# Sixteen-head attention on one NeuronCore: negated row maxima as three more contraction rows, and operand parts kept in DRAM in 8 KB pieces

### What is the reference?

```python
def _L0_xattn_ref(q, k, v, Wq, bq, Wk, bk, Wv, bv, Wo, bo):
    HEADS, D_K = 16, 8
    qh, kh, vh = proj(q, Wq, bq), proj(k, Wk, bk), proj(v, Wv, bv)   # (32, 16, 128, 8)
    scores = jnp.einsum('bhqd,bhkd->bhqk', qh, kh) / jnp.sqrt(D_K)
    attn = jax.nn.softmax(scores, axis=-1)
    out = jnp.einsum('bhqk,bhkd->bhqd', attn, vh)
    return out.transpose(0, 2, 1, 3).reshape(bs, -1, 128) @ Wo.T + bo

x = x + jnp.tanh(g_xattn[0]) * _L0_xattn_ref(_layernorm(x), ctx_1024, ctx_1024, ...)
# layer 2: the same with L2_xattn weights
```

### Which lines change?

The negated maxima, once transposed and copied to `negmax_t`, are moved by two small transfers per batch (24 pieces of 256 B each) onto contraction rows 48 to 50 of the query side of `parts_t`; on the key side these rows hold ones. The product with `pick` goes, and the second scores contract over 51 rows, the first over 48. The transpose of the maxima moves from the start of a step to the end of the step before, and ScalarE's copy moves behind the exponential there, followed by the two transfer issues. In DRAM the parts are laid out so that each contraction row of a group is one piece of 8 KB (before: 1 KB pieces); a write takes three transfers in place of one, a spread still six. The clears of `parts_t` (GpSimd, ScalarE) go, and VectorE sets the key side of the three buffers to one at the start. Three weight loads move from ScalarE's queue to SyncE's.

```diff
-    Q_PARTS = (0, 0, 1, 0, 2, 1)
-    K_PARTS = (0, 1, 0, 2, 0, 1)
-    READS = 16 * 2 * len(Q_PARTS)
+    Q_ROWS = ((0, 3, 0, 1), (3, 2, 1, 1), (5, 1, 2, 1))
+    K_ROWS = ((0, 1, 0, 3), (3, 1, 0, 2), (5, 1, 0, 1))
+    READS = 16 * 2 * 2 * len(Q_ROWS)
+    ROWS, SHIFT_ROWS = 48, 51
...
+    def write_parts(self, sp, n, side, parts, written):
+        kept = self.scratch[n, side].rearrange("c a (k r t) -> c r (a k) t", k=self.DK, r=self.PAIRS)
+        for part in range(3):
+            sp.dma_start(kept[part], parts[:, part]).then_inc(written, 16)
+
+    def set_ones(self, eng, i):
+        eng.memset(self.parts_t[i][:, 1], 1.0).then_inc(self.parts_clear[i], 1)
...
     def spread(self, sp, n, side, order):
-        rows = self.scratch[n, side].rearrange("(p i) c t -> i p c t", i=16)
-        for slot, part in enumerate(order):
-            sp.dma_start(self.parts_t[n % 3][slot:128:8, side], rows[:, :, part]).then_inc(self.part_in[n % 3], 16)
+        for a in range(2):
+            lo = 64 * a
+            for slot, copies, part, parts in order:
+                kept = self.scratch[n, side, part:part + parts, a]
+                if copies > 1:
+                    kept = kept.to_broadcast([copies, kept.shape[1]])
+                row = lo + self.DK * slot
+                sp.dma_start(self.parts_t[n % 3][row:row + self.DK * copies * parts, side], kept).then_inc(self.part_in[n % 3], 16)
...
-            sp.dma_start(self.scratch[n, 1], self.k_parts[n % 2][:]).then_inc(self.k_written, 16)
+            self.write_parts(sp, n, 1, self.k_parts[n % 2], self.k_written)
...
@@ scalar
-        n = self.batch(s, self.E_LAG)
-        if n is not None:
-            act.wait_ge(self.neg_turned, n + 1)
-            reach(act, self.e_ready, 2 * n - 2)
-            act.activation(self.negmax_t[n % 2][:], self.ps_neg, ACT.Copy).then_inc(self.neg_taken, 1)
...
         n = self.batch(s, self.E_LAG)
         if n is not None:
             exponentials(n, 0)
+        n = self.batch(s, self.NEG_LAG)
+        if n is not None:
+            act.wait_ge(self.neg_turned, n + 1)
+            act.activation(self.negmax_t[n % 2][:], self.ps_neg, ACT.Copy).then_inc(self.neg_taken, 1)
+            act.wait_ge(self.neg_taken, n + 1)
+            pt, cols = self.parts_t[n // GB % 3], slice(T * (n % GB), T * (n % GB) + T)
+            for lo in (0, 64):
+                act.dma_start(pt[lo + self.ROWS:lo + self.SHIFT_ROWS, 0, :, cols],
+                              self.negmax_t[n % 2][lo:lo + 24]).then_inc(self.neg_in[n % 2], 16)
...
@@ tensor, scores
-                    last = pe.matmul(self.ps_s[:, a, j], pt[lo:lo + 64, 0, p, T * j4:T * j4 + T],
-                                     pt[lo:lo + 64, 1, p, T * j4:T * j4 + T], start=True, stop=True)
+                    last = pe.matmul(self.ps_s[:, a, j], pt[lo:lo + self.ROWS, 0, p, T * j4:T * j4 + T],
+                                     pt[lo:lo + self.ROWS, 1, p, T * j4:T * j4 + T], start=True, stop=True)
...
@@ tensor, shifted
             if half == 0:
-                pe.wait_ge(self.neg_taken, n + 1)
+                pe.wait_ge(self.neg_in[n % 2], 32 * (n // 2 + 1))
             reach(pe, self.probs_ready, 2 * n + half)
             for j in range(4):
-                p = 4 * half + j
                 for a in range(2):
-                    lo = 64 * a
-                    pe.matmul(self.ps_e[:, a, j], pt[lo:lo + 64, 1, p, T * j4:T * j4 + T],
-                              pt[lo:lo + 64, 0, p, T * j4:T * j4 + T], start=True, stop=False)
-                for a in range(2):
-                    lo = 64 * a
-                    last = pe.matmul(self.ps_e[:, a, j], pick[lo:lo + 64, p], neg[lo:lo + 64], start=False, stop=True)
+                    lo, p = 64 * a, 4 * half + j
+                    last = pe.matmul(self.ps_e[:, a, j], pt[lo:lo + self.SHIFT_ROWS, 1, p, T * j4:T * j4 + T],
+                                     pt[lo:lo + self.SHIFT_ROWS, 0, p, T * j4:T * j4 + T], start=True, stop=True)
...
@@ tensor: the transpose into ps_neg moves from the start of the step (E_LAG) to behind scores(n, 1) (NEG_LAG)
...
@@ opening
+                    if 2 <= n < 5:
+                        load(sp, n)
...
-                a0.scalar(act, 0)
-                a0.clear_parts_scalar(act, 1)
-                a0.scalar(act, 1)
-                a0.clear_parts_scalar(act, 2)
-                for s in range(2, a0.STEPS):
+                for s in range(a0.STEPS):
                     a0.scalar(act, s)
-                    if s in (7, 11, 15):
-                        load(act, 2 + (s - 7) // 4)
...
-                a0.clear_parts(pool, 0)
...
+                for i in range(3):
+                    a0.set_ones(dve, i)
                 a0.vector(dve, 0)
...
-        scratch = [nc.dram_tensor(f"scratch{i}", (GROUPS, 2, D, 3, GT), BF16, kind="Internal").ap() for i in range(2)]
+        scratch = [nc.dram_tensor(f"scratch{i}", (GROUPS, 2, 3, 2, 64 * GT), BF16, kind="Internal").ap() for i in range(2)]
```

More of the change, by code:

```diff
@@ L202, in __init__ @@
         self.zeros = sb("zeros", [128, 2, PAIRS])
+        self.neg_in = [sem(f"neg_in{i}") for i in range(2)]
         self.ctx_in = [sem(f"ctx_in{i}") for i in range(3)]
@@ L285, in sync @@
             reach(sp, self.e_ready, 8 * (n - 2))
-            sp.wait_ge(self.k_written, 16 * (n + 1))
-            self.spread(sp, n, 1, self.K_PARTS)
+            sp.wait_ge(self.k_written, 48 * (n + 1))
+            self.spread(sp, n, 1, self.K_ROWS)
             if between is not None:
@@ L290, in sync @@
             sp.wait_ge(self.q_cut, n + 1)
-            sp.dma_start(self.scratch[n, 0], self.q_parts[n % 2][:]).then_inc(self.q_written, 16)
-            sp.wait_ge(self.q_written, 16 * (n + 1))
-            self.spread(sp, n, 0, self.Q_PARTS)
+            self.write_parts(sp, n, 0, self.q_parts[n % 2], self.q_written)
+            sp.wait_ge(self.q_written, 48 * (n + 1))
+            self.spread(sp, n, 0, self.Q_ROWS)
             if n + 2 < GROUPS:
@@ L422, in scalar @@
             act.wait_ge(self.k_made, n + 1)
-            reach(act, self.k_written, 16 * (n - 1))
+            reach(act, self.k_written, 48 * (n - 1))
             act.activation(self.k_parts[n % 2][:, 0], self.flat_a, ACT.Identity, bias=self.w["bk"]).then_inc(self.k_high, 1)
@@ L427, in scalar @@
             act.wait_ge(self.q_made, n + 1)
-            reach(act, self.q_written, 16 * (n - 1))
+            reach(act, self.q_written, 48 * (n - 1))
             act.activation(self.q_parts[n % 2][:, 0], self.flat_a, ACT.Identity, bias=self.w["bq"]).then_inc(self.q_high, 1)
@@ L457, in shifted @@
             j4 = n % GB
-            pt, neg, pick = self.parts_t[n // GB % 3], self.negmax_t[n % 2], g["pick"]
+            pt = self.parts_t[n // GB % 3]
             if half == 0:
-                pe.wait_ge(self.neg_taken, n + 1)
+                pe.wait_ge(self.neg_in[n % 2], 32 * (n // 2 + 1))
             reach(pe, self.probs_ready, 2 * n + half)
             for j in range(4):
-                p = 4 * half + j
                 for a in range(2):
-                    lo = 64 * a
-                    pe.matmul(self.ps_e[:, a, j], pt[lo:lo + 64, 1, p, T * j4:T * j4 + T],
-                              pt[lo:lo + 64, 0, p, T * j4:T * j4 + T], start=True, stop=False)
-                for a in range(2):
-                    lo = 64 * a
-                    last = pe.matmul(self.ps_e[:, a, j], pick[lo:lo + 64, p], neg[lo:lo + 64], start=False, stop=True)
+                    lo, p = 64 * a, 4 * half + j
+                    last = pe.matmul(self.ps_e[:, a, j], pt[lo:lo + self.SHIFT_ROWS, 1, p, T * j4:T * j4 + T],
+                                     pt[lo:lo + self.SHIFT_ROWS, 0, p, T * j4:T * j4 + T], start=True, stop=True)
             last.then_inc(self.e_ready, 1)
@@ L483, in values @@
             last.then_inc(self.pv_done, 1)
[L485 to L491, removed]
         n = self.batch(s, self.PV_LAG)
@@ L528, in tensor @@
             scores(n, 1)
+        n = self.batch(s, self.NEG_LAG)
+        if n is not None:
+            pe.wait_ge(self.negmax_ready, n + 1)
+            reach(pe, self.out_n_ready, n - 2)
+            reach(pe, self.neg_taken, n)
+            pe.transpose(self.ps_neg, self.negmax[n % self.BUFS][:].rearrange("t a r -> t (a r)"),
+                         g["ident_bf"][:]).then_inc(self.neg_turned, 1)
         n = self.group(s, 0)
@@ L1642 @@
     ("wo0", 128), ("wo2", 128), ("bv0", 1), ("bo0", 1), ("bq2", 1), ("bk2", 1), ("bv2", 1), ("bo2", 1),
[1 row of a table removed]
+    ("ob", 1), ("bp", 1), ("fb", 1),
     ("es", 128), ("eg", 1024), ("eu", 1024), ("ed", 1024),
@@ L1653 @@
 PACKED = sum(n for _, n in PACK)
-CUTS = [sum(n for _, n in PACK[:k]) for k in (0, 6, 18, 20, 22, len(PACK))]
+CUTS = [sum(n for _, n in PACK[:k]) for k in (0, 6, 17, 19, 21, len(PACK))]
 def psum_banks(nc, ctx, tag):
@@ L1661, in psum_banks, with opening @@
     return banks
```

(24 more changed lines are left out.)

### What did one profiled run look like?

How to read it: one execution, slowest core, us unless ns; L and a number is a source line. 1 busy time by engine, 2 the same in 40 slices (tenths; PEclk the granted TensorE clock), 3 DMA queues, 4 the chain that set the end, 5 groups by cost and what they waited for, 6 DMA issues and landing times. The chain is left out here.

```text
span 926.0 us, 21040 instructions
## 1 busy us (share of the span) xinstructions
PE 737.1 (80%) x7951; PEld 505.5 (55%) x7952; DVE 611.8 (66%) x1457; ACT 436.3 (47%) x759; POOL 257.8 (28%) x594
## 2 busy tenths in 40 slices
PE   3499999989999999969933434349999995658967
PEld 1256677756666666646722124126677773547856
DVE  3577787856666666546765667346887765975763
ACT  4167666652222222225512863436767764626621
POOL 4676556631000000000000009376555320200000
PEclk9999999999999999979975555558999997979975
DMA  4667443125444433111000000253444300001102
GB/s 138 204 182 214 140 146 133 31 66 120 93 93 90 94 84 80 23 34 46 12 1 0 1 1 0 91 159 103 154 159 135 121 3 1 1 23 41 30 11 79
DMA packets 67776, 72.69 MB, mean 78 GB/s; under 512 B 5008, under 2 KB 54880, under 8 KB 67424
## 3 DMA queue, kind: packets, MB, share of 16 engines
q1 hardware_dynamic: 66960, 67.43, 25.9%
q10 hardware_dynamic: 720, 3.95, 1.2%
HBM read 56.42 MB, written 14.94 MB: 77 GB/s over the span
## 5 line engine op out<-in xcount | busy, mean ns | idle before, releaser
L346 DVE TENSOR_REDUCE a_rowmax<-a_ps_s 128x8 f32<-128x1024 f32 x64 | 78.3, 1223 | 29.2 <-PE a_ps_s L452 27.7
L746 ACT ACTIVATE m_silu<-ps_s 128x512 f32<-128x512 f32 x64 | 38.2, 597 | 118.3 <-PE ps_e L784 117.9
L346 DVE TENSOR_REDUCE a_rowmax<-ps_s 128x8 f32<-128x1024 f32 x64 | 78.1, 1220 | 23.8 <-PE ps_s L452 22.7
L1395 POOL PARTITION_ALL_REDUCE m_peak<-m_in_localmax x1 | 0.4, 377 | 294.9 <-issue 294.9
L703 DVE TENSOR_TENSOR m_prod<-m_silu,ps_e 128x512 f32<-128x512 f32 x64 | 43.8, 685 | 57.0 <-ACT m_silu L746 57.0
L392 ACT ACTIVATE a_probs<-ps_e 128x1024 f32<-128x1024 f32 x64 | 65.6, 1026 | 27.5 <-PE ps_e L470 24.3
L392 ACT ACTIVATE a_probs<-a_ps_e 128x1024 f32<-128x1024 f32 x64 | 65.5, 1023 | 27.2 <-PE a_ps_e L470 23.7
L783 PE MATMUL ps_s<-m_xs,wp 128*128 128x512 f32 x128 | 66.3, 599 | 0.4 <-DVE m_hid L708 0.4
L784 PE MATMUL ps_e<-m_xs,wp 128*128 128x512 f32 x128 | 65.4, 592 | 0.0
L708 DVE TENSOR_TENSOR m_hid<-m_prod,a_parts_t 128x512 f32<-128x512 f32 x64 | 44.3, 692 | 8.4 <-DMA a_parts_t<-combine 1.5
L799 PEld LDWEIGHTS ps_o<-wp,m_hid 128*128 128x128 f32 x256 | 33.6, 192 | 15.3 <-issue 13.6
(11 more groups left out here) (397 smaller groups left out, 1915.3 us busy)
## 6 DMA issues: line engine op xcount, KB each, us to landing
a_parts_t<-scratch SPq DMA_DIRECT2D x192, 128.0 KB, 3.0
a_parts_t<-combine SPq DMA_DIRECT2D x16, 768.0 KB, 10.6
scratch<-a_k_parts SPq DMA_DIRECT2D x16, 384.0 KB, 2.7
scratch<-a_q_parts SPq DMA_DIRECT2D x16, 384.0 KB, 3.2
a_ctx_b<-ctx_t SPq DMA_DIRECT2D x16, 256.0 KB, 3.5
a_parts_t<-combine SPq DMA_DIRECT2D x16, 256.0 KB, 4.0
a_cs<-ctx_t SPq DMA_DIRECT2D x16, 256.0 KB, 2.7
x<-x_in SPq DMA_DIRECT2D x8, 256.0 KB, 4.3
```

The source lines that it names most:

```text
L346: dve.tensor_reduce(self.rowmax[n % self.BUFS][:, :, 4 * half:4 * half + 4], self.ps_s, AX.X, ALU.max).then_inc(self.max_ready, 1)
L746: act.activation(self.silu[k % 2][:], self.ps_g[k % 2], ACT.Silu).then_inc(self.silu_ready, 1)
```

### How fast was the old version?

| what | value |
|---|---|
| median of 3 runs | 934.14 us (920.55 to 937.21) |
| profiled execution: its time / its span | 928.46 us / 926.0 us |
| mean granted TensorE clock | 0.88 |
| TensorE busy | 737.1 us (80%) |
| VectorE busy | 611.8 us (66%) |
| ScalarE busy | 436.3 us (47%) |
| GpSimd busy | 257.8 us (28%) |
| DMA packets | 67776, of them 54880 under 2 KB; 72.69 MB |
| row maximum (L346), 128 in all | 1.22 us each |
| exponential (L392), 128 in all | 1.02 us each |
| product with `pick` (L470), 1024 in all | 220 ns each |
| clear of a `parts_t` buffer on ScalarE (L253) | 3.60 us each |

### What was expected?

The prediction took TensorE to bound the kernel where the change acts, busy for all 92 us from 644 to 736. Its terms summed as 934 - 21 + 13 - 1 = 925 us, range 900 to 952.

### What happened to the run time?

New time over old: 1.324, so slower.

The changed kernel takes 1228.27 us (median, 1225.96 to 1230.91) against 931.18 us before, a ratio of 1.324 with a 95% interval of 1.311 to 1.337: 297 us slower.

A forecast was written before the change was run, and what follows sets the result against it.

The forecast's parts named there:

- the larger pieces should shorten the spreads: Start of each attention stage: shorter spreads, ScalarE freed of clears, against three writes and VectorE's setting to one; 1 us gained in all.
- The loop of the small transfers: Through ScalarE in each step: 4.1 to 4.4 us when quiet, over 5 us when loaded; hands back 13 us.
- the small transfers' net gain of 8 us: Over 64 steps: 21 us saved by removing the products with the selection tile, 13 us handed back by the new loop.
- a lower granted clock: TensorE's clock: a possible further loss on top of the 959 us case, given no size.
- The rival in the prediction, 959 us: Small transfers average 2.7 us, loop needs 4.8 against 4.4 us, 64 steps lose 0.4 us each; slower overall given 0.24.

### Why was the prediction wrong?

The prediction said 925 us, range 900 to 952; the kernel takes 1228 us.

**The main cause is the layout in DRAM, and in it how few DMA engines the reads use.** With the layout alone the kernel took 1183.7 us, 254 us more than before, where the whole change costs 297. The new view of DRAM puts three parts, or two copies, or the one part in front. Packet counts, and the number of 8 KB packets in flight at a time, show that such reads run on three, two and eight of the sixteen engines. With the rows of a head in front instead, same bytes and same pieces of 8 KB, all run on eight: the layout alone then took 1015.8 us, and the complete change 1098.6 us. So 168 us of the layout's 254, or 130 us of the complete change, are the crowded engines.

**The step that failed: "the larger pieces should shorten the spreads", counted with the start of the stages as 1 us gained.** I read larger pieces as cheaper and never asked how many engines take part. The layout lengthened the spreads. The average DMA share (0.37 before and after, from 100 to 180 us, which is 5.9 engines' worth) cannot show it: after the change 2.8 of the 5.9 are 8 KB pieces, and over the span these were mostly two or three at a time; the rest is other transfers.

**What is left of the layout, 86 us, is not settled.** In the layout on eight engines TensorE waits 60 us for the spreads. It is not the number of write transfers: with each write of the kernel before split in three, still on sixteen engines, it took 935.0 us, no more than 0.5% from before. Reads on eight engines, writes on eight engines (with both, SyncE waits 5.0 to 5.1 us for a write to land instead of 2.6 to 2.8) and the 8 KB pieces remain, and no run separates them.

**The loop of the small transfers** (exponential, copy, issues, landing, second scores, exponential) **was right in its quiet size and wrong beside the new spreads.** I put the landing at 2.0 to 2.3 us on quiet steps and the issues before it at 0.3 us; from the copy to the landing both together take 2.3 us. Beside spreads I put the landing at 3 us or more; after the change the time from the copy has a median of 5.6 us, a tenth takes 10 us or more, and with the spreads on eight engines the median is 3.2 us. So the small transfers are the form in which most of the loss is seen (TensorE waits 166 us for them and 45 us for the spreads), though the layout is its cause. A reader who goes by the waits alone would blame the wrong part. That they run on the same engines as the reads is not in the records, which carry no engine number. (The parts listed for the loop add up to 4.04 to 4.34 us, not 4.1 to 4.4; nothing hangs on it.)

**The second step that failed: the small transfers' net gain of 8 us (21 saved, 13 given back) had the wrong sign.** Alone, with the old layout, they made it 67 us slower (998.1 us). The loop was priced, but not ScalarE's own time: the two issues keep its queue 1.5 us a step, where I had 0.3 us. From 644 to 736 us before the change ScalarE is busy 66 us, which is 3.2 us for each step of 4.4; with 1.5 us in which it computes nothing, my estimate is 4.7 us, more than the step had. But it is not the issues as such: the same issues added to the kernel before, with nobody waiting for their data, cost 7 us, because they ran beside the exponential. Nor is it the landing, for which TensorE waited 8 us in all. What the trace shows is a row on ScalarE: exponential, copy, wait for the copy, 1.5 us of issues, and only then the work that TensorE needs next; from 100 to 180 us TensorE waits 13.1 us for the copy of the outputs and is busy 59.3 us instead of 79.0. That this order is the cause is read from timelines and not proved by a run that changes it alone: the same run also moves the transpose and the copy of the maxima to the end of the step before.

**The sum.** 168 us for the crowded engines, 86 us for the rest of the layout and 45 us for the rest of the change on top of it make 298 us (before rounding) against 297 measured. On top of spreads on eight engines the rest of the change costs 83 us, and behind crowded ones part of that is hidden. Of these 83 us (88 between the two profiled spans), 67 us lie in the 64 steps (225.9 and 209.4 us for the two stages against 187.2 and 180.9), as against 63 us with the small transfers alone in the old kernel, so there the price is that of the small transfers; the others lie where the two stages start. There the setting of three buffers to one, 3.47 us each on VectorE ahead of its first useful work, lengthens TensorE's wait for the first inputs by 5.7 us in the first stage and 7.1 us in the second. It, the moved weight loads and the 51 and 48 contraction rows in place of 64 were not measured alone.

**TensorE's clock.** The prediction said that a lower granted clock could come on top. It fell from 1.00 to 0.65 from 100 to 180 us, after TensorE had begun to wait. Every run with an idle TensorE shows some of this (0.70 with the layout alone, 0.91 with it on eight engines, 0.96 with the small transfers alone), so the costs above include slower products; how much of them that is was not separated.

**The rival in the prediction, 959 us**, named the landing of the small transfers beside spreads, at 2.7 us on average, as the way to a slower kernel. From the copy it is 5.8 us on average, but the layout that stretched it was not among the rivals, so that the rival pointed at this wait was partly luck.

### What carries over to other kernels?

Before changing how data lies in DRAM, write down for each transfer the slowest dimension of both its sides: in these runs a leading dimension of three parts or two copies put the transfer on three or two engines, and the mean DMA share did not show it. Put rows in front, and count the closing packets of 4 bytes afterwards. Where a transfer must be issued behind a short operation of the same engine, count the issue time as time of that engine (two issues took 1.5 us here); beside a long one it can be almost free.

### What did the runs show of the hardware?

- Engines per transfer follow the shape, not the size: a read of 192 KB ran on three engines, one of 128 KB on two and one of 64 KB on eight; with rows in front all ran on eight, which leaves 704 more closing packets, as it should (192 x 8 less 64 x 13). The 128 KB reads of before ran on sixteen.
- An issue of a transfer of 24 pieces on three engines takes ScalarE's queue 0.73 us, more than the 0.34 us for one of 1024 KB on sixteen. The Trainium skill, "DMA: Bandwidth & Descriptors", section "Issuing engines are not separate DMA queues", calls the time to initiate a transfer usually small relative to the transfer; here the issues of a pair are 1.5 of the 2.3 us from the copy to the landing, so for transfers as small as 6 KB the measurement decides.
- Issues overlap a running activation: 1.49 us of them hid behind 1.02 us of exponential and idle time at a price of 7 us for 64 pairs. Behind a copy that they had to wait for, they started only when it had ended.
- Mean time of an 8 KB piece: 0.38 us with the reads on three, two and eight engines, 0.54 us with all on eight.
